# Prologue and ramp of an eight-factor pre-norm attention kernel: weights of the first head split per matrix, rows of x normalised by two engines, first products waiting for parts of x

## The edit

The weights of head 0 are no longer scaled into a buffer of their own, rounded in one go and split by GpSimd: ScalarE scales and rounds each matrix from the loaded weights, k and q first, and VectorE makes the low part of each from the loaded weights. Of the four row tiles of a chunk of x ScalarE normalises two and GpSimd two. The first k and q products wait for the part of x and of the weights that they read. The first k piece comes ahead of the turn of chunk 1, the turn of chunk 3 behind the scores of slot 0, and head 1's maximum and spread move back; head 1's weights load after head 0's splits. In slots 0 to 5 ScalarE takes the pieces ahead of the exponentials, and VectorE takes the pieces of its own slot; three pieces go to the end of their slots. The "spread" product takes its two operands the other way around, and the scale of the weights is written before the factors made of its inverse. The fillers (keep_warm) are placed anew.

```diff
-    PIECES = [("max", 0, 0), ("spread", 0, 0), ("k", 0, 0), ("max", 1, 0), ("k", 0, 1), ("spread", 1, 0), ("k", 0, 2), ("q", 0, 2), ("q", 0, 1)]
-
-    RAMP = {1: [("k", 0, 3)], 2: [("q", 0, 3)], 3: [("q", 0, 0)], 4: [("v", 0, 0)], 5: [("v", 0, 1), ("v", 0, 2), ("v", 0, 3)],
-            6: [("k", 1, 0)], 7: [("q", 1, 0)], 8: [("k", 1, 1)], 9: [("q", 1, 1)], 10: [("k", 1, 2), ("max", 2, 0)], 11: [("q", 1, 2)],
-            12: [("k", 1, 3), ("spread", 2, 0)], 13: [("q", 1, 3)], 14: [("v", 1, 0)], 15: [("v", 1, 1)], 18: [("v", 1, 2)], 19: [("v", 1, 3)]}
+    PIECES = [("max", 0, 0), ("spread", 0, 0), ("k", 0, 0), ("k", 0, 1), ("k", 0, 2), ("q", 0, 2), ("q", 0, 1), ("max", 1, 0)]
+
+    RAMP = {0: [("spread", 1, 0)], 1: [("k", 0, 3)], 2: [("q", 0, 3)], 3: [("q", 0, 0)], 4: [("v", 0, 0)],
+            5: [("v", 0, 1), ("v", 0, 2), ("v", 0, 3)], 6: [("k", 1, 0)], 7: [("q", 1, 0)], 8: [("k", 1, 1)], 9: [("q", 1, 1)],
+            10: [("k", 1, 2)], 11: [("q", 1, 2)], 12: [("k", 1, 3)], 13: [("q", 1, 3)], 14: [("v", 1, 0)], 15: [("v", 1, 1)],
+            18: [("v", 1, 2)], 19: [("v", 1, 3)]}
+
+    RAMP_LATE = {10: [("max", 2, 0)], 12: [("spread", 2, 0)], 19: [("k", 2, 1)]}
...
+
+    ACT_ROWS = 2
...
             def load_weights(h):
-                if h > 0:
-                    sp.wait_ge(w_scaled, h)
+                if h == 1:
+                    sp.wait_ge(first_w_hi, 4)
+                    sp.wait_ge(first_w_lo, 4)
+                if h > 1:
+                    sp.wait_ge(w_scaled, h - 1)
                 sp.dma_start(w_raw[:, :, :], weights[h:h + 1].rearrange("i p j d -> p (i j) d")).then_inc(w_loaded, 16)
...
                 pool.wait_ge(newton_step, 4 * (c + 1))
-                nc.gpsimd.tensor_tensor(out=mean_rstd[:, a:b], in0=rstd[:, a:b], in1=mean_var[:, a:b, 0], op=ALU.mult).then_inc(mean_step, 1)
+                m = a + ACT_ROWS
+                nc.gpsimd.tensor_tensor(out=mean_rstd[:, a:m], in0=rstd[:, a:m], in1=mean_var[:, a:m, 0], op=ALU.mult).then_inc(mean_step, 1)
                 pool.wait_ge(mean_step, 2 * c + 1)
-                nc.gpsimd.tensor_scalar(out=neg_mean_rstd[:, a:b], in0=mean_rstd[:, a:b], scalar1=-1.0, scalar2=None,
+                nc.gpsimd.tensor_scalar(out=neg_mean_rstd[:, a:m], in0=mean_rstd[:, a:m], scalar1=-1.0, scalar2=None,
                                         op0=ALU.mult).then_inc(mean_step, 1)
+                for t in range(m, b):
+                    nc.gpsimd.tensor_scalar(out=xn[:, t, :], in0=acc[:, t, :], scalar1=mean_var[:, t, 0:1], scalar2=rstd[:, t:t + 1],
+                                            op0=ALU.subtract, op1=ALU.mult).then_inc(xn_ready[c], 1)
 
             def factor_sum(r):
                 if r == 1:
@@ -433,11 +448,8 @@
                 nc.gpsimd.tensor_tensor(out=f_sum[:, :, :], in0=f_raw[:, 0, :, :] if r == 1 else f_sum[:, :, :],
                                         in1=f_raw[:, r, :, :], op=ALU.add).then_inc(f_sum_step, 1)
 
-            first_newton(0)
-            first_newton(1)
-            weights_lo(0)
-            first_newton(2)
-            first_newton(3)
+            for c in range(NC):
...
                 elif what == "spread":
-                    last = mm(to[:, 0:4], spread32[:, :], top_diag[:, :], start=True, stop=True)
+                    pe.wait_ge(top_ready, h + 1)
+                    last = mm(to[:, 0:4], top_scaled[:, 0:1].broadcast_to([P, P]), ident32[:, 0:4], start=True, stop=True)
                 elif what == "centre":
                     pe.wait_ge(f_sum_step, R - 1)
                     for kd in range(KD):
                         last = mm(to[:, 0:D], spread32[:, :], f_sum[:, kd, :], start=(kd == 0), stop=(kd == KD - 1))
                 elif what in "kq":
-                    if (what, c) == ("k", 0):
-                        pe.wait_ge(w_hi_done, h + 1)
-                        pe.wait_ge(w_lo_done, 2 * h + 1)
+                    if c == 0 and h > 0:
+                        pe.wait_ge(w_hi_done, h)
+                        pe.wait_ge(w_lo_done, 2 * h - 1)
                     n = 0
                     for wt, xt in ((w_hi, xt_hi), (w_hi, xt_lo), (w_lo, xt_hi)):
+                        if h == 0:
+                            pe.wait_ge(first_w_lo if wt is w_lo else first_w_hi, 1 + "kq".index(what))
                         for kd in range(KD):
+                            if h == 0:
+                                pe.wait_ge(xt_lo_done if xt is xt_lo else xt_hi_done, KD * c + kd + 1)
                             last = mm(to, w_part(wt, h, "qk".index(what))[:, kd, :], xt[:, kd, c * BANK:(c + 1) * BANK],
                                       start=(n == 0), stop=(n == 3 * KD - 1))
                             n += 1
                 else:
-                    if c == 0:
-                        pe.wait_ge(w_lo_done, 2 * h + 2)
+                    if c == 0 and h > 0:
+                        pe.wait_ge(w_lo_done, 2 * h)
+                    if c == 0 and h == 0:
+                        pe.wait_ge(first_w_hi, 4)
+                        pe.wait_ge(first_w_lo, 4)
                     for b in range(TPC):
                         t = c * TPC + b
...
             def head0(what, h, c):
-                if what in "kq":
-                    pe.wait_ge(xt_hi_done, KD * (c + 1))
...
-            keep_warm(2)
+            keep_warm(8)
             head0("spread", 0, 0)
+            keep_warm(6)
             turn_x(0)
-            keep_warm(16)
+            keep_warm(8)
+            head0("k", 0, 0)
             turn_x(1)
-            head0("k", 0, 0)
-            head0("max", 1, 0)
+            head0("k", 0, 1)
             turn_x(2)
-            head0("k", 0, 1)
-            head0("spread", 1, 0)
             head0("k", 0, 2)
             head0("q", 0, 2)
             head0("q", 0, 1)
-            turn_x(NC - 1)
+            head0("max", 1, 0)
 
             def values(k, part):
...
                 scores(k)
+                if k == 0:
+                    turn_x(NC - 1)
                 for i in SLOT_PIECES.get(k, ()):
-                    if PIECES[i] == ("k", 0, NC - 1):
-                        pe.wait_ge(xt_hi_done, KD * NC)
-                        pe.wait_ge(xt_lo_done, KD * NC)
                     piece(i)
                 values(k - LAG_PV, 0)
                 output(k - LAG_OUT)
                 values(k - LAG_PV, 1)
+                for i in LATE_PIECES.get(k, ()):
+                    piece(i)
                 if ffn_step_of(k) is not None:
                     ffn_step(ffn_step_of(k))
...
 
+            def first_weights_hi(j):
+                act.wait_ge(w_scale_ready, 1)
+                nc.scalar.mul(w_hi[:, 0, j, :], w_raw[:, j, :], w_scale[:, j:j + 1]).then_inc(first_w_hi, 1)
+
             def weights_scaled(h):
                 act.wait_ge(w_scale_ready, h + 1)
-                if h > 0:
-                    act.wait_ge(w_lo_done, 2 * h)
+                if h > 1:
+                    act.wait_ge(w_lo_done, 2 * (h - 1))
                 for j in range(4):
                     last = nc.scalar.mul(w_s[:, j, :], w_raw[:, j, :], w_scale[:, j:j + 1])
...
                 act.wait_ge(mean_step, 2 * (c + 1))
-                for t in range(c * TPC, (c + 1) * TPC):
+                for t in range(c * TPC, c * TPC + ACT_ROWS):
                     nc.scalar.activation(xn[:, t, :], acc[:, t, :], ACT.Identity, bias=neg_mean_rstd[:, t:t + 1],
                                          scale=rstd[:, t:t + 1]).then_inc(xn_ready[c], 1)
 
             first_rstd(0)
             act_normalise(0)
-            weights_scaled(0)
+            first_weights_hi(1)
+            first_weights_hi(0)
+            xt_hi_part(0)
             first_rstd(1)
-            weights_hi(0)
-            xt_hi_part(0)
+            first_weights_hi(2)
+            first_weights_hi(3)
             act_normalise(1)
+            head0_hi("k", 0)
+            xt_hi_part(1)
             first_rstd(2)
-            xt_hi_part(1)
             act_normalise(2)
-            head0_hi("k", 0)
+            head0_hi("k", 1)
             xt_hi_part(2)
             first_rstd(3)
-            head0_hi("k", 1)
             head0_hi("k", 2)
             head0_hi("q", 2)
...
             def slot(k):
+                for i in SLOT_PIECES.get(k, ()):
+                    piece_hi(i)
                 if k < LAG_PV:
                     exponentials(k)
-                for i in SLOT_PIECES.get(k, ()):
-                    piece_hi(i)
                 if k in SPLIT_AT:
                     weights_scaled(SPLIT_AT[k])
                     weights_hi(SPLIT_AT[k])
                 hi_part(k - LAG_HI)
                 if k >= LAG_PV:
                     exponentials(k)
+                for i in LATE_PIECES.get(k, ()):
+                    piece_hi(i)
                 second_rstd(k)
...
 
-            def head_scales(h, gmax):
+            def head_scales(h, gmax, done):
```

(89 more changed lines are left out.)

## The computation

```python
x = L0_attn_x                                   # 1 x 2048 x 256
n = layernorm(x)
for each of 16 heads i:                         # W_K, W_Q, W_V: 16 x 128 x 256
    k, q, v = n @ W_K[i].T, n @ W_Q[i].T, n @ W_V[i].T      # 2048 x 128
    s = q @ k.T, causal mask, / sqrt(128)
    z[i] = softmax(s) @ v
x = x + concat(z) @ W_O.T                       # W_O: 256 x 2048
x = x + (layernorm(x) @ sum of 8 factors of 256 x 256) / sqrt(8) + bias
```

## Baseline

| | |
|---|---|
| median of three runs | 1126.09 us (1125.44 to 1127.45) |
| profiled execution | 1125.72 us, span 1123.8 us |
| PE busy | 1095.1 us (97%) |
| DVE busy | 937.5 us (83%) |
| ACT busy | 761.9 us (68%) |
| POOL busy | 640.2 us (57%) |
| chain that ended last | PE 93%, DVE 4%, issue 1%, ACT 1%, DMA 1% |

### Its profile

The page is one execution under the profiler, slowest core; times in us unless marked ns, Lnnn a source line. Parts: engine busy times, 40 slices in busy tenths (PEclk is TensorE's granted clock), DMA queues, the critical chain, the costliest instruction groups (busy, mean ns, idle before and its releaser), DMA issues.

```text
span 1123.8 us, 30257 instructions
## 1 busy us (share of the span) xinstructions
PE 1095.1 (97%) x11742; PEld 812.3 (72%) x11742; DVE 937.5 (83%) x2939; ACT 761.9 (68%) x1107; POOL 640.2 (57%) x377
## 2 busy tenths in 40 slices
PE   6799999999999999999999999999999999999998
PEld 4466677776877777786777768777686777768777
DVE  6687888888888888888888888888888888888896
ACT  5866576676767667676776767667676766766762
POOL 2345765465565655655555556456564655645674
PEclk9999999999999999999999999999999999999999
DMA  5387679788798979778898877979798896887885
GB/s 192 65 155 127 122 132 156 141 148 143 150 141 135 157 133 156 138 137 157 126 163 128 164 128 141 159 134 154 133 157 142 127 171 123 137 143 137 148 152 122
DMA packets 582508, 159.40 MB, mean 142 GB/s; under 512 B 574048, under 2 KB 580320, under 8 KB 582368
## 3 DMA queue, kind: packets, MB, share of 16 engines
q1 hardware_dynamic: 582368, 157.49, 80.0%
HBM read 12.71 MB, written 2.10 MB: 13 GB/s over the span
## 4 chain that ended last, share of the span: by engine, by line
PE 93%; DVE 4%; issue 1%; ACT 1%; DMA 1%; SPq 0%; DVEq 0%; ACTq 0%
PE m_ps L503 14%; PE s_ps L626 10%; PE s_ps L628 10%; PE s_ps L627 10%; PE z_ps L574 8%; PE z_ps L575 8%; PE z_ps L576 8%; PE m_ps L514 7%; PE o_ps L576 3%; PE o_ps L574 3%; PE o_ps L575 3%; PE o_ps L639 1%; PE o_ps L641 1%; PE o_ps L640 1%; PE z_ps L639 1%; PE z_ps L641 1%
## 5 line engine op out<-in xcount | busy, mean ns | idle before, releaser
L467 POOL TENSOR_TENSOR p_lo<-prob,p_hi 128x1280 f16<-128x1280 f32 (+15 forms) x256 | 573.1, 2253 | 439.6 <-ACT p_hi L757 439.6
L768 ACT ACTIVATE prob<-s_ps,exp_bias,c_score 128x1280 f32<-128x1280 f32 (+15 forms) x256 | 322.7, 1260 | 91.4 <-DVE exp_bias L960 91.3
L576 PE MATMUL z_ps<-pt_hi,v_lo 128*128 128x128 f16 x1600 | 281.2, 219 | 0.0
L575 PE MATMUL z_ps<-pt_lo,v_hi 128*128 128x128 f16 x1600 | 281.2, 219 | 0.0
L574 PE MATMUL z_ps<-pt_hi,v_hi 128*128 128x128 f16 x1600 | 281.1, 219 | 0.0
L757 ACT CAST p_hi<-prob 128x1280 f16<-128x1280 f32 (+15 forms) x256 | 279.7, 1092 | 1.6
L944 DVE TENSOR_REDUCE max_left<-s_ps 128x1 f32<-128x1024 f32 (+7 forms) x240 | 232.9, 970 | 33.5 <-PE s_ps L628 30.7
L626 PE MATMUL s_ps<-k_hi,q_hi 128*128 128x512 f16 (+3 forms) x640 | 222.3, 347 | 2.7 <-issue 2.7
L627 PE MATMUL s_ps<-k_lo,q_hi 128*128 128x512 f16 (+3 forms) x640 | 222.3, 347 | 0.0
L628 PE MATMUL s_ps<-k_hi,q_lo 128*128 128x512 f16 (+3 forms) x640 | 219.8, 347 | 0.0
L574 PEld LDWEIGHTS z_ps<-pt_hi,v_hi 128*128 128x128 f16 x1600 | 157.5, 98 | 9.2 <-issue 0.2
(11 more groups left out here) (162 smaller groups left out, 2168.7 us busy)
## 6 DMA issues: line engine op xcount, KB each, us to landing
w_raw<-in_weights SPq DMA_DIRECT2D x16, 512.0 KB, 4.4
pt_hi<-p_hi SPq DMA_TRANSPOSE x256, 3.8
pt_lo<-p_lo SPq DMA_TRANSPOSE x256, 3.7
acc<-in_L_attn_x SPq DMA_DIRECT2D x4, 512.0 KB, 7.0
f_raw<-in_L_ffn_factors SPq DMA_DIRECT2D x1, 2048.0 KB, 9.0
out_x<-f_raw SPq DMA_DIRECT2D x16, 128.0 KB, 1.8
bias_row<-in_L_ffn_bias SPq DMA_DIRECT2D x1, 128.0 KB, 8.9
```

Source lines behind the costliest of these rows:

```text
L467: nc.gpsimd.tensor_tensor(out=p_lo[:, p_place(k), columns(k)], in0=prob[:, p_place(k), columns(k)], in1=p_hi[:, p_place(k), columns(k)], o ...
L575: mm(z_bank(k), v_hi[:, hp, b, :], pt_lo[:, pt, b0 + b, :], start=False, stop=False)
L576: last = mm(z_bank(k), v_lo[:, hp, b, :], pt_hi[:, pt, b0 + b, :], start=False, stop=(b == n - 1))
L768: nc.scalar.activation(prob[:, p_place(k), columns(k)], s_ps[:, :, :].rearrange("p b n -> p (b n)")[:, b0 * BANK:b0 * BANK + w], ACT.Exp, ...
```

## Measured

Change in run time: -0.71%.

The changed kernel took 1117.94 us (1117.26 to 1119.41), the kernel before 1126.62 us with the run made beside it: ratio 0.9929, 95% interval 0.9914 to 0.9943, about 8.0 us faster (7.5 us between the two profiled executions, 1125.72 and 1118.23 us).

A forecast was written before the change was run, and what follows sets the result against it. The prediction took TensorE as the bound over the whole span, but ScalarE and VectorE at the start. Gains of 1.0 + 2.0 + 1.8 = 4.8 us gave 1126.1 - 4.8 = 1121.3 us, range 1118.6 to 1124.6.

The forecast's parts named there:

- First scores at 26.7 us, 4.8 us earlier: Prologue: the gains sum to 4.8 us, bringing the first attention scores from 31.47 us to near 26.7 us.
- Half of each normalisation off ScalarE, 1.0 us for each chunk: Prologue: ScalarE normalises half the rows of x, priced at 1.0 us each time; 1.0 us enters the sum.
- The weights, 1.8 us: Prologue: 2.65 us of scaling and rounding become 0.43 us per matrix, two of four ahead of x: 1.8 us gained.
- The fourth chunk off the path to the first scores, 2.0 us: Prologue: the fourth chunk's normalisation and turn move behind the first scores, leaving that path whole: 2.0 us gained.
- The crowded slots to 50 us move forward with the start: Slots up to 50 us: ScalarE has about 5 us less work, so they move forward and do not absorb the gain.
- this order as a risk: Slots 0 to 5: copying pieces ahead of the exponentials might help stall those slots by 7 us.
- The steady part has no less work: After the start: work is not reduced, so the 4.8 us arrive at the end almost whole.
- The rival that was named: Slots 0 to 5: head 1's later weights and pieces before exponentials stall 7 us, giving 1128.5 us; chance of slower 0.07.

## Review

### Why the direction was right and the account wrong

**The main cause.** The 8 us come from how pieces (the products that make k, q, v and the weights' scales of the next head) that share one PSUM bank follow each other behind the first ten slots (a slot is the work of one tile of 128 query rows), and not from the prologue. The kernel before, with nothing of the new prologue, but with three pieces (largest weight and scale of head 2, k of chunk 1 of head 2) at the end of their slots and the bank of each maximum given back one VectorE operation earlier, took 1118.78 us, against 1117.94 us for the whole change and 1125.75 to 1126.62 us for the kernel before in the runs beside them. The other way round, the changed kernel with only the three pieces put back took 1124.53 us, and with only the later release 1119.11 us; read at the starts of the scores the three pieces are worth 6.25 us there, 1.6 us of it a fallen clock, and the release 1.7 us. In the kernel before, TensorE stood still 1.5, 2.0 and 1.5 us at those pieces, as the bank they write was still being copied out, and 1.2 us once in slot 21. Between the traces of the kernel before and the changed kernel the three pieces make 4.7 us, slot 21 makes 1.3 us, and the earlier release in the later heads 1.6 us; 0.46 us of this pays for the start. Each is time of TensorE, which bounds the rest of the kernel, and so arrives at the end whole. That a gain was forecast and a gain came is luck: the parts that the prediction added up left the scores 0.46 us behind at slot 10, and the parts that brought the time had no term in it.

**"First scores at 26.7 us, 4.8 us earlier": the step that failed.** They came at 32.35 us, against 31.30 us before. Its terms:

- *Half of each normalisation off ScalarE, 1.0 us for each chunk.* ScalarE's two rows did fall to 1.09 us. But the turn waits for all four, and GpSimd took 2.44 us for its two, against 1.97 to 2.08 us for four on ScalarE. The term has the wrong sign: about 0.4 us lost per chunk. With all rows on ScalarE the first scores came 1.33 us earlier. The prediction priced only the engine that got less work. The Trainium skill (GPSIMD Engine Reference, section Engine selection) puts GpSimd at roughly line rate for one input tensor. Here one instruction with one tensor and two scalars per row took 1.22 us for 256 columns, no less than GpSimd's split of two input tensors of 512 columns (1.13 us) and over twice ScalarE's 0.5 us, and the measurement decides.
- *The weights, 1.8 us.* The first product did start at 13.25 us and not at 17.98 us. It was not what the first scores wait for: those need three chunks of x. ScalarE's passes over the weights on the way to the second chunk did shrink from 2.65 to 0.9 us, and yet that chunk's rows began at 15.29 us, at 15.03 us before, and the third chunk's at 21.61 us, at 19.06 us before. 1.8 us of the latter is the new order of ScalarE (20.87 us with all rows on ScalarE): the root of a chunk now stands behind the copies of the chunk before it, and from the root to the rows it takes 2 us of small steps on ScalarE and GpSimd (19.54 to 21.61 us), which before ran beside the turn and the copies. This is read from the traces; no run put the order back. The prediction took a place earlier in the order for a gain and did not follow each chunk's own chain (rows, turn, copy, root of the next).
- *The fourth chunk off the path to the first scores, 2.0 us.* This happened: before, TensorE waited 1.35 us for its rows and then turned them, and in the changed kernel it did neither ahead of the first scores. But the turn and one small product came back in slot 0 as 1.0 us: the 1.05 us of delay at slot 0 are 2.05 us at slot 1.
- *Left out: the clock.* TensorE waited 2.85 and 2.2 us for GpSimd's rows, and the granted clock stood at 0.50 from 20 to 30 us (the level of 1.2 GHz). Before the change its waits from 15 to 30 us were 1.57 us at most, and the clock was at 1.00 from 20 to 30 us. With all rows on ScalarE, where one wait was 2.50 us, the clock fell too. With fillers in those waits it stayed at 1.00 (2.4 GHz), and the whole kernel took 1116.38 us, with all scores 1.9 us earlier than in the changed kernel and, at slot 10, 1.47 us ahead of the kernel before. The Trainium skill (TensorE: Matmul & The Clock Gate, section What's actually happening) says the gate is set "based on how busy the PE has been recently"; the run with fillers in the waits agrees, with 1.00 in place of 0.50.

**"The crowded slots to 50 us move forward with the start."** They did not need to: TensorE was busy 9.68 of 10 us from 40 to 50 us, 7.42 before, from a later start. The new order of pieces, exponentials and splits in slots 0 to 5 did that; with the old order there the changed kernel took 1122.38 us, with the scores 4.2 us later from slot 8 on and 4.69 us behind the kernel before. So the order only pays the new prologue's debt: at slot 8 the changed kernel is still 0.46 us behind. The prediction named this order as a risk, and it was worth 4.2 us.

**"The steady part has no less work."** True of busy time (1096.6 us against 1095.1), and yet 6.0 us of idle time went from slots 10 to 21 (from 0.46 us behind to 5.54 ahead), and about 1.6 us more in steps of some 0.13 us per head. TensorE's busy 97.34 of 100 us from 100 to 200 us, with its waits of 1.5 and 1.2 us, stood in the trace before; three late pieces and one moved signal in the diff aimed at it, and the prediction gave them no term.

**The rival that was named** (head 1's weights loaded later, 7 us of stalls) did not come about: the maximum of those weights was ready at 28.5 us, and TensorE took it at 31.98 us. One stall of 1.31 us did come in slot 7, at a bank that VectorE had not yet copied out.

### What to carry to other kernels

When a change touches many places, set the start of each stage of the bounding engine side by side before and after: a gain shows as a step, and the step names its place. Where two pieces of work share a bank, put other work of TensorE between them, and release the bank at the last read of it, not at the end of the calculation. When work is split over two engines, price the slower share, since the next stage waits for it, and look what the wait does to TensorE's clock.

### What the runs showed of the hardware

- GpSimd took 1.22 us for a 128x256 float32 row tile (subtract and multiply by two scalars per row), ScalarE 0.52 to 0.55 us for the same result.
- A wait of TensorE of 2.04 us cost 2.2 us with the clock at 1.00 behind it in one kernel, and one of 1.99 us cost 3.8 us with a clock of 0.58 from 88 to 92 us in another. Nearly the same wait had two prices; what decides between them was not tried.
- Sixteen 128x128 float32 transposes in each of two waits of 2.85 and 2.2 us held the clock at 1.00 from 20 to 30 us, where it was 0.50 without them.
- The kernel before came in two groups of times, 1125.4 to 1126.2 us at a mean granted clock of 0.998 and 1127.2 to 1127.9 us at 0.995. What happens in the second group no trace shows.
- One VectorE operation of 0.23 us took 1.42 and 1.03 us at the same place (slot 20, once in sixteen heads) in the two kernels that have it in the form of four columns, and never in the six traces of kernels that have it with one column. What holds it up was not tried and stays open; with the bank released ahead of it, it cost nothing.
